# Source edges ordered by block of nodes alone, and pipeline drains in place of VectorE's waits for its own results

**Profile.** The page is one execution under the profiler, slowest core; times in us unless marked ns, Lnnn a source line. Parts: engine busy times, 40 slices in busy tenths (PEclk is TensorE's granted clock), DMA queues, the critical chain, the costliest instruction groups (busy, mean ns, idle before and its releaser), DMA issues. The chain is left out here.

```text
span 10879.9 us, 118569 instructions
## 1 busy us (share of the span) xinstructions
PE 6748.0 (62%) x28359; PEld 3907.1 (36%) x28359; DVE 6013.2 (55%) x19329; ACT 2961.2 (27%) x9449; POOL 5767.4 (53%) x6086
## 2 busy tenths in 40 slices
PE   3444455555885666666666777774555569856665
PEld 2444344444443344433334111132333333323332
DVE  8555544442004766644444999966555579943333
ACT  1000010102883222200001877862222236600000
POOL 2665666665003666566661888852555530036665
PEclk8666665656997877777776999986666669978888
DMA  3111111111555333333332555543666646523333
GB/s 100 44 48 42 45 49 46 47 45 48 177 177 155 94 94 94 84 93 91 92 93 68 173 172 172 173 108 89 184 190 187 185 134 176 175 69 92 93 92 83
DMA packets 790829, 1189.10 MB, mean 109 GB/s; under 512 B 162029, under 2 KB 633523, under 8 KB 777229
## 3 DMA queue, kind: packets, MB, share of 16 engines
q0 software_dynamic: 246400, 552.44, 19.4%
q1 hardware_dynamic: 543757, 629.10, 17.7%
HBM read 923.59 MB, written 257.40 MB: 109 GB/s over the span
## 5 line engine op out<-in xcount | busy, mean ns | idle before, releaser
L1078 POOL DMA_INDIRECT ring<-scaled_table,idx_s x832 | 787.7, 947 | 1173.1 <-DVEq L188 774.4
L952 POOL DMA_INDIRECT big<-x_table,rec_d_sb x808 | 808.8, 1001 | 1074.1 <-DMA x_table<-big 715.0
L1660 POOL DMA_INDIRECT ring<-att_table,rec_d_sb x808 | 776.9, 961 | 798.9 <-DVE acc L1772 311.1
L1331 PE MATMUL bank<-ring,wts 128*128 128x512 f32 x1664 | 932.7, 644 | 371.5 <-issue 139.0
L307 POOL DMA_INDIRECT rec_s<-acc,big x784 | 791.9, 1010 | 672.9 <-DVE big L532 423.9
L1028 PE MATMUL bank<-iota 128*128 128x512 bf16 x2448 | 1091.9, 446 | 0.0
L1253 POOL DMA_INDIRECT ring<-y_table,idx_s x832 | 812.3, 976 | 401.3 <-DVEq L188 191.2
L307 POOL DMA_INDIRECT rec_d<-x_res,big x784 | 795.7, 1015 | 405.6 <-issue 250.3
L1078 POOL DMA_INDIRECT ring<-h_table,rec_d_sb x808 | 765.0, 947 | 457.7 <-issue 189.6
L441 PE MATMUL bank<-big,wts 128*128 128x25 f32 x3136 | 571.8, 325 | 597.3 <-issue 490.2
L1039 PE MATMUL bank<-big,ring 128*128 128x256 f32 x1616 | 620.4, 473 | 487.1 <-issue 332.6
(11 more groups left out here) (318 smaller groups left out, 14433.4 us busy)
## 6 DMA issues: line engine op xcount, KB each, us to landing
weights_dram<-acc SPq DMA_DIRECT2D x104, 1024.0 KB, 4.5
ring<-weights_dram SPq DMA_DIRECT2D x832, 128.0 KB
rows_spill<-ring SPq DMA_DIRECT2D x808, 128.0 KB
big<-rows_spill SPq DMA_DIRECT2D x808, 128.0 KB, 2.2
ring<-key_dram SPq DMA_DIRECT2D x98, 1024.0 KB
big<-dl_dram SPq DMA_DIRECT2D x50, 512.0 KB
ring<-y_table,idx_s POOLq DMA_INDIRECT x832
ring<-scaled_table,idx_s POOLq DMA_INDIRECT x832
```

Of the source, the lines that this page charges most:

```text
L952: g.indirect_dma_start(out=xg[:, c % RG, :], out_offset=None, in_=x_table, in_offset=bass.IndirectOffsetOnAxis(ap=recd3i[:, c, D_IDX:D_IDX ...
L1078: g.indirect_dma_start(out=slot[:, c % ring_len, :], out_offset=None, in_=table, in_offset=bass.IndirectOffsetOnAxis(ap=index(c), axis=0)) ...
L1331: pe.matmul(ps[6 + u % 2], oh1[c // 4 % 2][:, c % 4, :], mid[:, c % 2, 0:512], start=(c % GS == 0), stop=(c % GS == GS - 1)).then_inc(summ ...
L1660: g.indirect_dma_start(out=ag[:, n % R3, :], out_offset=None, in_=att_table, in_offset=bass.IndirectOffsetOnAxis(ap=recd3i[:, n, D_IDX:D_I ...
```

**Timings so far.**

| what | value |
|---|---|
| time, median of 3 | 10,907.31 us (10,906.31 to 10,917.21) |
| the profiled execution's own time | 10,881.72 us |
| its span | 10,879.9 us |
| TensorE matmul busy | 6,748.0 us (62%) |
| VectorE busy | 6,013.2 us (55%) |
| GpSimd busy | 5,767.4 us (53%) |
| ScalarE busy | 2,961.2 us (27%) |
| DMA, mean over the span | 109 GB/s |

**Reference program.**

```python
edge_index = jnp.stack([src, dst])
x = _layernorm(x + _L0_gnn_ref(x, edge_index, edge_weight, ...))          # weights by degrees of src and dst; two sums by dst
x = _layernorm(x + _L1_gnn_ref(x, edge_attr_8, edge_attr_4, ..., edge_index))  # gather by dst, sum by src
x = _layernorm(x + _L2_gnn_ref(x, ..., edge_attr_3, edge_index))           # attention: softmax and sum by dst
x = _layernorm(x + _L3_gnn_ref(src, dst, x, L3_gnn_W, L3_gnn_b))           # gather scaled[dst], sum by src
# in _L0_gnn_ref:
deg_out = jax.ops.segment_sum(edge_weight, src, num_segments=N_NODES)
norm = edge_weight * jax.lax.rsqrt(deg_out[src] * deg_in[dst] + EPS)
```

**Change tried.** The source order is made by block of 128 nodes only, not by node. A first pass makes a one-hot row of each edge's block (25 blocks), and TensorE sums it over all lanes and batches, for where each block begins. A second pass takes two products for each batch of 16 columns (the sum over all lanes, and minus the sum over the lanes at and behind one's own), and VectorE scans along the columns within a block, adds the block's base and makes the row numbers. These passes stand ahead of everything else of the preparation. Then both counts by node are made, with the edge weights' three bf16 parts in the same product, and the destination order is ranked as before, with picks one batch behind the ranks and row numbers two behind. GpSimd waits for the attributes by quarter and for the destination's fields only ahead of its own scatters. In the preparation `then_v` becomes a drain; in three later stages (the sums by destination of the first layer, the attention's logits, the last layer's sums) waits of VectorE for its own semaphore become drains too, and the logits' products get a third buffer.

```diff
+        def drained(ins):
+
+            v.drain()
...
-            g.wait_ge(attrs_staged.s, 4 * QUARTERS)
-            g.wait_ge(fields_staged.s, 1)
             for k, (stage, table, landed) in enumerate(((stage_s, rec_s_dram, scattered_s),
                                                         (stage_d, rec_d_dram, scattered_d))):
+                g.wait_ge(fields_staged.s, k + 1)
                 for j in range(EJ):
+                    if k == 0 and j % EH == 0:
+                        g.wait_ge(attrs_staged.s, 4 * (j // EH + 1))
                     if j % BJ == 0:
                         g.wait_ge(rows_ready.s, k * NBATCH + j // BJ + 1)
...
+        def blocks_tensor():
+
+            for b in range(NBATCH):
+                pe.wait_ge(blocks_hot.s, b + 1)
+                pe.matmul(ps[0][:, 0:BJ * NB], ones_b, hot_b[b % 2],
+                          start=(b == 0), stop=(b == NBATCH - 1)).then_inc(blocks_counted.s, 1)
+
+        def places_tensor(b):
+
+            pe.wait_ge(blocks_hot.s, NBATCH + b + 1)
+            if b >= 2:
+                pe.wait_ge(rows_ready.s, b - 1)
+            pe.matmul(ps[2 + b % 2][:, 0:BJ * NB], ones_b, hot_b[b % 2], start=True, stop=True)
+            pe.matmul(ps[4 + 3 * (b % 2)][:, 0:BJ * NB], at_or_behind, hot_b[b % 2],
+                      start=True, stop=True).then_inc(blocks_summed.s, 1)
 
         def count_tensor(k, b):
 
             at_b = k * NBATCH + b
             pe.wait_ge(counted_hot.s, at_b + 1)
             for q in range(BJ):
-                ins = pe.matmul(ps[0][:, k * NB:(k + 1) * NB], cnt_lo[at_b % 2][:, q, :], cnt_hi[at_b % 2][:, q, :],
+                ins = pe.matmul(counts[k], cnt_lo[at_b % 2][:, q, :],
+                                cnt_w[at_b % 2][:, q].rearrange("p s k -> p (s k)"),
                                 start=(b == 0 and q == 0), stop=(b == NBATCH - 1 and q == BJ - 1))
             ins.then_inc(counted_used.s, 1)
 
...
-            for q in range(BJ):
-                pe.matmul(ps[6][:, k * P:k * P + 3 * NB], hot_lo[at_b % 2][:, q, :],
-                          hot_w[at_b % 2][:, q].rearrange("p s k -> p (s k)"),
-                          start=(b == 0 and q == 0), stop=(b == NBATCH - 1 and q == BJ - 1))
-
...
         def prepare_tensor():
+            pe.wait_ge(consts.s, 2)
+            blocks_tensor()
+            pe.wait_ge(keys_ready.s, 1)
+            for q in range(7):
+                width = min(P, EJ - q * P)
+                ins = pe.transpose(key_bank[q // 4][0:width, (q % 4) * P:(q % 4 + 1) * P],
+                                   key_f[:, q * P:q * P + width], ident)
+            ins.then_inc(key_turned.s, 1)
+            for b in range(NBATCH):
+                places_tensor(b)
+            pe.wait_ge(key_kept.s, 1)
             for k in range(2):
-                pe.wait_ge(keys_ready.s, k + 1)
-                for q in range(7):
-                    width = min(P, EJ - q * P)
-                    ins = pe.transpose(key_bank[k][q // 4][0:width, (q % 4) * P:(q % 4 + 1) * P],
-                                       key_f[k][:, q * P:q * P + width], ident)
-                ins.then_inc(key_turned.s, 1)
-            for b in range(NBATCH):
-                count_tensor(0, b)
-            start_tensor(0)
-            pe.wait_ge(key_kept.s, 2)
-            for b in range(NBATCH):
-                rank_tensor(0, b)
-                count_tensor(1, b)
-                pick_tensor(0, b)
-            start_tensor(1)
-            for b in range(NBATCH):
-                rank_tensor(1, b)
-                pick_tensor(1, b)
+                for b in range(NBATCH):
+                    count_tensor(k, b)
+            start_tensor()
+            pe.wait_ge(rows_ready.s, NBATCH)
+            for b in range(NBATCH + 1):
+                if b < NBATCH:
+                    rank_tensor(b)
+                if b >= 1:
+                    pick_tensor(b - 1)
 
         def field(out_f, key, shift, mask):
-            then_v(v.tensor_scalar(tmp_i, key, shift, mask, ALU.logical_shift_right, ALU.bitwise_and))
-            then_v(v.tensor_copy(out_f, tmp_i))
+            drained(v.tensor_scalar(tmp_i, key, shift, mask, ALU.logical_shift_right, ALU.bitwise_and))
+            drained(v.tensor_copy(out_f, tmp_i))
+
+        def blocks_vector(b, pass_i):
+            at_b = pass_i * NBATCH + b
+            if pass_i == 0:
+                if b >= 2:
+                    v.wait_ge(blocks_counted.s, b - 1)
+            elif b >= 2:
+                v.wait_ge(blocks_summed.s, b - 1)
+            v.tensor_tensor(hot_b[b % 2].rearrange("p (k j) -> p k j", k=NB), lanes(iota_p[:, 0:NB], NB, BJ),
+                            rows(key_hi[0][:, b * BJ:(b + 1) * BJ], NB, BJ), ALU.is_equal).then_inc(blocks_hot.s, 1)
+
+        def block_starts_vector():
+            v.wait_ge(blocks_counted.s, NBATCH)
+            drained(v.tensor_reduce(units, ps[0][:, 0:BJ * NB].rearrange("p (k j) -> p k j", k=NB), AX.X, ALU.add))
+            unit_starts(GS * P, units, ends_s)
+            drained(v.tensor_scalar(base, firsts, float(GS * P), None, ALU.mult))
+
+        def block_places_vector(b):
+
+            js = slice(b * BJ, (b + 1) * BJ)
+            v.wait_ge(blocks_summed.s, b + 1)
+            drained(v.tensor_tensor_scan(behind, restart, ps[2 + b % 2][:, 0:BJ * NB], 0.0, ALU.mult, ALU.add))
+            drained(v.tensor_tensor(behind3, behind3, lanes(base, NB, BJ), ALU.add))
+            v.tensor_copy(base, behind3[:, :, BJ - 1])
+            drained(v.tensor_tensor(sums, behind, ps[4 + 3 * (b % 2)][:, 0:BJ * NB], ALU.add))
+            drained(v.tensor_tensor(sums, sums, hot_b[b % 2], ALU.mult))
+            drained(v.tensor_reduce(place, sums.rearrange("p (k j) -> p j k", k=NB), AX.X, ALU.add))
+            table_rows(0, js, b, NCS)
 
         def count_vector(k, b):
             js, at_b = slice(b * BJ, (b + 1) * BJ), k * NBATCH + b
             if at_b >= 2:
                 v.wait_ge(counted_used.s, at_b - 1)
             v.tensor_tensor(cnt_lo[at_b % 2], rows(iota_p, BJ, P), lanes(key_lo[k][:, js], BJ, P), ALU.is_equal)
-            v.tensor_tensor(cnt_hi[at_b % 2], rows(iota_p[:, 0:NB], BJ, NB), lanes(key_hi[k][:, js], BJ, NB),
-                            ALU.is_equal).then_inc(counted_hot.s, 1)
-
+            drained(v.tensor_tensor(hot_hi[at_b % 2], rows(iota_p[:, 0:NB], BJ, NB), lanes(key_hi[k][:, js], BJ, NB),
+                                   ALU.is_equal))
+            v.tensor_tensor(cnt_w[at_b % 2], hot_hi[at_b % 2].rearrange("p j (o k) -> p j o k", o=1)
+                            .to_broadcast([P, BJ, 4, NB]),
+                            w_part[:, :, js].rearrange("p s (j o) -> p j s o", o=1).to_broadcast([P, BJ, 4, NB]),
+                            ALU.mult).then_inc(counted_hot.s, 1)
+
...
+        def unit_starts(unit, counted_edges, ends):
+
+            drained(v.tensor_scalar(units_i, counted_edges, float(unit - 1), None, ALU.add))
+            drained(v.tensor_scalar(units_i, units_i, unit.bit_length() - 1, None, ALU.logical_shift_right))
+            drained(v.tensor_copy(units, units_i))
+            drained(v.tensor_tensor_scan(ends, units, zeros.to_broadcast([P, NB]), 0.0, ALU.add, ALU.add))
+            drained(v.tensor_tensor(firsts, ends, units, ALU.subtract))
...
-            v.tensor_tensor(hot_w[at_b % 2], hot_hi[at_b % 2].rearrange("p j (o k) -> p j o k", o=1)
-                            .to_broadcast([P, BJ, 3, NB]),
-                            w_part[:, :, js].rearrange("p s (j o) -> p j s o", o=1).to_broadcast([P, BJ, 3, NB]),
-                            ALU.mult).then_inc(ranked_hot.s, 1)
...
+        def rows_vector(b):
+            v.drain()
+            v.wait_ge(picks_done.s, 2 * b + 2)
+            drained(v.tensor_tensor(picked_rows, hot_hi[b % 4],
+                                   pick_bank[b % 2][:, 0:BJ * NB].rearrange("p (j k) -> p j k", j=BJ), ALU.mult))
+            drained(v.tensor_reduce(place, picked_rows, AX.X, ALU.add))
+            drained(v.tensor_tensor(place, place, earlier[:, (b % 4) * BJ:(b % 4 + 1) * BJ], ALU.add))
+            table_rows(1, slice(b * BJ, (b + 1) * BJ), b, NCD)
+
+        def table_rows(k, js, b, chunks):
+
+            drained(v.tensor_copy(place_i, place))
...
+            v.wait_ge(src_in.s, 48)
+            field(key_hi[0], src_i, 7, (1 << 20) - 1)
+            for b in range(NBATCH):
+                blocks_vector(b, 0)
+            v.memset(stage_s[:, :, 14:16], 0.0)
+            v.memset(stage_d[:, :, D_ONE], 1.0)
+            v.drain().then_inc(consts.s, 1)
+            v.wait_ge(dst_in.s, 48)
+            v.tensor_copy(key_f, dst_i).then_inc(keys_ready.s, 1)
             field(stage_s[:, :, S_SL], src_i, 0, P - 1)
+            v.tensor_copy(stage_s.bitcast(I32)[:, :, S_IDX], dst_i)
+            v.drain().then_inc(fields_staged.s, 1)
+            block_starts_vector()
+            for b in range(NBATCH + 1):
+                if b < NBATCH:
```

(205 more changed lines are left out.)

132 lines of the change are left out of this document (49 added, 83 removed).

**Forecast.** GpSimd's scatters were taken to set the preparation's end: 100 us start plus 2,087 us of scatters is 2,187 instead of 2,666 us, 480 us less, so 10,907 - 480 = 10,427 us, range 10,330 to 10,550 us.

**After the run.** The kernel now needs 1.5% more time.

The changed kernel takes 11,084.95 us (median of 10, 11,025.51 to 11,114.58), the kernel before 10,912.26 us (10,875.09 to 10,942.1): recorded ratio 1.0149, 95% interval 1.0124 to 1.0174 (the plain quotient of the medians is 1.0158). It is slower, by about 173 us; the profiled execution took 11,093.2 us, with a span of 11,091.3 us.

What follows compares the result with a forecast made beforehand.

Steps and rivals of the forecast that it cites:

- the scatters: Preparation, GpSimd: source scatters run without stalls from about 100 us, at 1.33 us each.
- the expected gain: Preparation: the last scatter at 2,187 us instead of 2,666, so 480 us less for the kernel.
- VectorE's and TensorE's pace beside unbroken scatters: Preparation: 5 to 6 us per block-pass batch, about 500 us for both counts, destination ranking from about 900 us.
- the ranking's pace: Destination ranking: some 10 us a batch, perhaps doubled by TensorE's slow picks, still no slower than GpSimd, lead 200 us.
- The rival of the prediction: Preparation: uninterrupted scatters and VectorE's wide operations hinder each other, 1.7 us a scatter, 11,007 us in all; chance of slower 0.03.
- Drains: Three later stages: the drains stand off their critical path, effect within 10 us.

**Why the prediction was wrong.**

The forecast was 10,427 us (10,330 to 10,550 us), faster than the 10,912 us of the kernel before; the changed kernel takes 11,085 us and is slower.

**The main cause.** While GpSimd issued indirect scatters without a pause, VectorE and TensorE each soon got no more than about one instruction done per 1.40 us, however short it was. The change took GpSimd's waits out of the source scatters, and with them the pauses in which VectorE and TensorE had done their work. They then fell so far behind that GpSimd stood idle for 475 us between the last source and the first destination scatter. With a pause of 8.8 us put back after every 32 source scatters, and nothing else changed, the kernel took 10,820 us in place of 11,085: 213 us more waiting for GpSimd made it some 250 us faster (265 us by these medians, of which 15 us are a shift between the two series that the kernel before shows as well), and faster than the kernel before (ratio 0.9915).

**Right: the scatters.** It was said that scatters would start at about 100 us and then run without stalls at 1.33 us. They started at 52 us and took 1,069.5 us for 784, 1.36 us each. Of the expected gain, 346 us were there at the last source scatter (1,121 instead of 1,467 us).

**The step that failed: VectorE's and TensorE's pace beside unbroken scatters.** The prediction added up durations of operations: 5 to 6 us for a batch of the block pass, about 500 us for the counts, so that the ranking by destination would start at about 900 us with a lead of 200 us. The sum was right for idle scatters: the first batches took 5.5 us, and with the source scatters held back until the counts were done all of them took 5.5 to 6.4 us, the counts 4.6 us, and the first scatter came at 791 us. But after 20 to 30 scatters steps of 1.40 us from instruction to instruction set in, and a block batch took 18.2 or 21.0 us (13 or 15 instructions of 1.40 us) and a count batch 44.8 us (32 instructions of TensorE) in place of 4.6. When the last source scatter was issued, at 1,121 us, the block pass was done but only 6 of 98 counts had been started, and the other 92 with the first ranks filled the gap. The durations in the profile's groups could not tell it: they are the same before and after (2,277 and 2,284 ns). The lag lay in the idle time, put down to "issue" and to semaphores that came 39 us late.

A second, smaller miss is the ranking's pace. The prediction granted TensorE's picks (the products that look up each edge's place) a doubling, to some 20 us a batch, no slower than GpSimd. Beside the destination scatters a batch took some 25 us, against some 21 us for 16 scatters, and besides the gap GpSimd waited 246 us more for row numbers there, where the kernel before had waited 155 us.

**What the profile before showed of it, and how it was misread.** GpSimd's 579 us of waiting for row numbers were read as pure loss. After a first wait of 181 us, ahead of the first scatter, the rest was taken in pauses, most of 6 to 17 us and every 32 or 48 scatters, and in and just behind most of them two batches were done. The picks' gaps of 467 us put down to "issue" were seen, and taken as a factor of two on TensorE. Here are picks (L441) of the kernel before beside its destination scatters, and behind a pause:

```profile
1511.82 0.20 PE L441 MATMUL bank<-big,wts 128*128 128x25 f32 x1 [1.21 <-issue]
1511.98 0.96 POOL L307 DMA_INDIRECT rec_d<-x_res,big  x1 [0.30 <-issue]
1513.21 0.29 PEld L441 LDWEIGHTS bank<-big,wts 128*128 128x128 f32 x1 [2.51 <-issue]
1513.24 0.96 POOL L307 DMA_INDIRECT rec_d<-x_res,big  x1 [0.30 <-issue]
1513.91 0.20 PE L441 MATMUL bank<-big,wts 128*128 128x25 f32 x1 [1.89 <-issue]
...
1521.10 0.95 POOL L307 DMA_INDIRECT rec_d<-x_res,big  x1 [6.90 <-DVE big L532]
...
1523.98 3.75 PE L441 MATMUL bank<-big,wts 128*128 128x25 f32 x32
```

Beside the scatters the picks come singly, 0.7 to 2.1 us apart between 1,500 and 1,514 us; in and behind the pause TensorE catches up, and 32 picks take 3.75 us. It looks like the same effect, kept small by the pauses. With the source scatters held back, so that the ranking met them unpaused, a rank batch took 184.8 us in place of some 25.

**The rival of the prediction** was that scatters and wide operations of VectorE would slow the scatters to 1.7 us. The outcome was slower, but not by that: a source scatter took 1.36 us. The Trainium skill, "SBUF — State Buffer", section "SBUF: two separate sides", says that GpSimd and VectorE take a shared pair of ports in turns, for a whole instruction. A single scatter did take 1.79 us while VectorE's product of two buffers (1.82 us) ran, which agrees; but that is some 0.7 us in a batch of 44.8, and VectorE's operations did not get longer. It grows with the pace of the counts: in the kernel with the pauses, where all 98 count batches went on beside 256 scatters, a scatter was busy for 1.24 us on average, and for 0.96 us behind that stretch.

**Drains.** It was said that those of the later stages change less than 10 us. The kernel before with these alone: ratio 1.0003 (0.9981 to 1.0025), which fits but cannot tell 10 us from nothing. With semaphore waits in place of the drains in the preparation's chains the changed kernel took 11,076 us, and a block batch 18.2 or 21.0 us just the same. The Trainium skill, "VectorE: DVE Perf Modes", section "The DRAIN you can't avoid", has chains of copies take the same time with a semaphore behind each as with one at the end. No run here compares these two; what was compared is a semaphore wait with a drain, and in the slow stretch a batch took the same time with either.

**What stays open.** That unbroken issue of scatters causes it is shown by adding pauses and by moving the scatters away. The pauses also let all scatters under way land; what a pause without that does was not tried. By which path one engine's issue holds back the others' instructions is not shown. Traffic is no likely path: the DMA engines were busy for 3 to 4% between 100 and 900 us. Nor is the clock one: TensorE's granted clock was 1.00 from 100 to 1,300 us. It looks like a backlog that fills and drains: it sets in only after 20 to 30 scatters, and TensorE's semaphore still rose late at 1,138.5 us, when the last scatter had started 17 us before and no DMA packet had started since 1,126 us. The spans and clocks on record for every execution come from the profiler, so no run here tells whether recording has a part in it. That other kinds of GpSimd's work do the same was not tried.

The 43 us that the changed kernel's profiled execution lost behind the last scatter are not explained either. The profiled executions of all the kernels took 8,204 to 8,279 us from there to the end, and the run with the scatters held back, whose later stages are the same as the changed kernel's, took 8,206 us.

**What to carry to other kernels.**

Before a wait of GpSimd is taken out as waste, look at what the other engines do in it: here a chain of many small instructions needed the pauses between scatters, and the sum of their durations said nothing on their pace. Where scatters run for hundreds of microseconds beside such a chain, count the chain's instructions too, and compare one batch's time in a stretch with scatters and in one without. If they differ, short pauses at even distances can be worth more than unbroken issue.

**What was not expected of the hardware.**

- After 20 to 30 indirect scatters in a row, VectorE and TensorE each started or completed one instruction per 1.40 us on average, with weight loads and products counted singly: 13 and 15 instructions of VectorE took 18.2 and 21.0 us, 32 and 132 of TensorE 44.8 and 184.8 us. A drain or a semaphore update added nothing to these steps.
- TensorE's last product of a count batch started at 1,011.48 us and its semaphore rose at 1,050.3 us, 39 us later; a wait put down to "remote" can be such a late rise.
- A pause of 8.8 us after every 32 scatters, with all scatters landed in it, was enough: the counts took 4.6 us each with 256 scatters issued beside them in 470 us.
